# A two-layer interaction network on Trainium2: the VectorE and TensorE loop reordered, and two of five field groups added on GpSimd

## The chip, the cores and the metric

One Trainium2 chip, one core. The metric is the device time of one execution in microseconds. The kernel before took 2844.2 us in the median of 3 runs (2839.99 to 2844.56). TensorE is the matmul engine (PE in the profile), VectorE is DVE, ScalarE is ACT, GpSimd is POOL, and SyncE (SP) starts the DMAs.

## What is computed

512 samples with 40 fields of 32 channels pass through two layers. Per sample b and channel k each layer forms a 40 x G matrix of products, takes a softmax over its first axis (the 40 fields f), weights it with a third vector, and contracts all of it with a matrix. G is 40 in layer 0 and 200 in layer 1. The first layer's output feeds the second.

```python
for wq, wk, wv, cw in params:            # two layers
    x0_wk, x0_wv, xi_wq = inputs * wk, inputs * wv, res * wq
    phi = einsum('bfk,bgk->bkfg', x0_wk, xi_wq)
    alpha = softmax(phi, axis=2)          # over the 40 fields f
    x = alpha * transpose(x0_wv, (0, 2, 1))[:, :, :, None]
    out = einsum('bkc,cj->bjk', x.reshape(B, K, -1), cw[0])
    outs.append(out); res = out
return concatenate(outs, axis=1).sum(axis=-1)   # sum over k
```

## The kernel before, in words

128 tiles of 4 samples x 32 channels run through a software pipeline. In step t of the loop the second layer works on tiles t, t-1 and t-2, and the first layer prepares tiles t+1 to t+5. Every engine has its own instruction stream, written out by hand, and semaphores couple them. Tiles 4 to 121 run in a hardware loop of two tiles per round; those before and behind it are unrolled. All engines use the same helper `tiles_of`, so their loops turn over at the end of a tile.

Second layer, per tile, in two halves h = 0 and 1. The 40 fields are held as 5 groups (fa = 0 to 4) of 8.
- TensorE makes the exponents in 10 chunks per half (`arg_chunk`, L320) into three PSUM banks; ScalarE takes the exponential of each (`exps`, L508) into E, which holds four half tiles of 5 x 800 elements per partition.
- `sums` (L336) adds E over the fields with products with ones_f: 5 groups x 4 units per half, each fp32 product recorded as two matmuls.
- VectorE takes the reciprocal of a tile's sums (L757) and splits it into three bf16 parts (L761 to L767).
- `spread` (L347) brings the three parts to all partitions: four times per tile (h, p), 6 matmuls each. After each, VectorE multiplies that quarter of E (`normalise`, L772; E lies in SBUF, the factor in PSUM).
- `ksum` (L362, L367) contracts the half tile with v_st into psZ. GpSimd makes v_st (`build_v`, L621). ScalarE copies psZ to zS (`z_copy`, L557), and SP stores it to z_dram, which a last stage multiplies with cw1 (L482).

First layer, on tiles ahead: GpSimd forms the products (`products0` L630, `args0` L638 and L642), VectorE the maximum (`max0`, L715 to L723), ScalarE one exponential of 1600 elements (L513), VectorE sum and reciprocal (L727, L733), GpSimd weights it (`weight0`, L660 and L662), TensorE transposes (L381) and multiplies with cw0 (L389).
The q steps turn the first layer's output into bf16 parts for the second: `q_stage` on VectorE (step 0 L743, step 1 L747 and L748, step 2 L751 and L752; those of steps 1 and 2 read two SBUF operands) alternates with `q_cast` on ScalarE (L539 to L544). `write_q` on SP stores them. `a_rows` (L648, L655) does the like for the field side, once per two tiles, three operations on GpSimd.

The order on each engine is the order in its `body`. On VectorE: reciprocal and parts, normalise (0,0), normalise (0,1), q step 1, max0, q step 2, first-layer sum and reciprocal, normalise (1,0), normalise (1,1), q step 0. On GpSimd: products0, build_v, weight0, args0 (product, then shift).

Of the kernel before, what the change touches and what calls it, by code (L numbers as in the profile page):

```python
# [6 lines left out]
G = J  # L7
# [21 lines left out]
CHUNKS = FA * 2  # L29
ARG_BANK = [0, 1, 2, 0, 1, 2, 0, 1, 2, 1]  # L30
# [19 lines left out]
def cin_kernel(nc, x_rows, x_units, w_rows, wv_units, cw0, cw1, ident_d, sum_f, bcast_k, sum_k, col_mask, diag_m, out):  # L50
# [3 lines left out]
    with ExitStack() as ctx:  # L54
# [29 lines left out]
        E = sb("E", [P, 4, FA, GU * G])  # L84
        a_flat = sb("a_diag", [P, 2 * U * KK * FB * FA], bf16)
# [51 lines left out]
        exp_done = sem("exp_done")  # L137
        sum_done = sem("sum_done")
# [31 lines left out]
        block = ctx.enter_context(nc.Block())  # L170

# [18 lines left out]
        def _(sp):  # L190
# [51 lines left out]
            def body(t, s):  # L242
# [68 lines left out]
        def _(pe):  # L311
            def arg_chunk(n, c, h, s):

                fa, a = divmod(c, 2)
# [14 lines left out]
            def sums(t, h, e):  # L329
                i = 2 * t + h  # L330
                pe.wait_ge(exp_done, (i + 1) * CHUNKS)
                if h == 0 and pos(t):
                    pe.wait_ge(part_step, 4 * t)
                for fa in range(FA):
                    for ul in range(GU):
                        mm = nc.tensor.matmul(psS[32 * ul:32 * ul + 32, 0:G], ones_f[:, h], E[:, e, fa, ul * G:(ul + 1) * G],  # L336
                                              start=h == 0 and fa == 0, stop=h == 1 and fa == FA - 1, skip_group_check=True)
                mm.then_inc(sum_done, 1)

            def spread(t, h, p):  # L340
                i = 2 * t + h
                pe.wait_ge(part_step, 4 * (t + 1))
                if pos(2 * i + p):
                    pe.wait_ge(norm_done, 2 * i + p)
                for j in range(2):
                    for n in range(3):
                        mm = nc.tensor.matmul(psB[:, j * G:(j + 1) * G], bck[:, h, 2 * p + j, :], r_part[:, n, :],  # L347
                                              start=n == 0, stop=n == 2)
# [50 lines left out]
            def body(t, s):  # L399
                T = t + 3  # L400
                s_of[0] = 1 - s
                for h in range(2):
                    n = 2 * t + h
                    e = (2 * s + h) % 4

                    def chunks(*cs):
                        if live(t):
                            for c in cs:
                                arg_chunk(n, c, h, s)

                    if h == 0 and live(t):
                        group_ready(t, s)
                    chunks(0, 1)
                    if h == 0 and live(t + 2):
                        l0_ksum(t + 2)
                    chunks(2)
                    if h == 0:
                        if live(t - 1):
                            sums(t - 1, 1, (e + 3) % 4)
                        if live(t - 2):  # L420
                            ksum(t - 2, 1, s, (e + 1) % 4)
                        chunks(3, 4, 5)
                        if live(T):
                            l0_transpose(T, 0)
                            l0_transpose(T, 1)
                        if live(t - 1):
                            spread(t - 1, 0, 0)
                        chunks(6)
                        if live(T):
                            l0_transpose(T, 2)  # L430
                            l0_transpose(T, 3)
                        chunks(7)
                        if live(T):
                            l0_product(T, 0, 2)
                        chunks(8)
                        if live(T):
                            l0_product(T, 2, 4)
                        if live(t - 1):
                            spread(t - 1, 0, 1)
                        chunks(9)  # L440
                        if live(T):
                            l0_product(T, 4, 5)
                    else:
                        if live(t):
                            sums(t, 0, (e + 3) % 4)
                        if live(t - 1):
                            ksum(t - 1, 0, 1 - s, (e + 1) % 4)
                            spread(t - 1, 1, 0)
                        chunks(3, 4, 5)
                        if live(T):  # L450
                            l0_product(T, 5, 7)
                        chunks(6)
                        if live(T):
                            l0_product(T, 7, 9)
                        chunks(7)
                        if live(T):
                            l0_product(T, 9, 11)
                        chunks(8)
                        if live(T):
                            l0_product(T, 11, NCH0)  # L460
                        chunks(9)
                        if live(t - 1):
                            spread(t - 1, 1, 1)

            def between(t):
                if t == FIRST:
                    pe.wait_ge(loaded, 16 * N_CONST)
                if t == 0:
                    pe.wait_ge(bck_ready, 1)

            tiles_of(pe, body, between)
# [3 lines left out]
            pe.wait_ge(loaded_cw1, 48)  # L475
            for n in range(B // P):
# [398 lines left out]
```

## Time and profile of the kernel before

| | |
|---|---|
| Median of the runs | 2844.2 us (2839.99 to 2844.56, 3 runs) |
| The profiled execution | 2851.44 us, span of its instructions 2849.5 us |
| Mean granted TensorE clock | 0.984 of 2.4 GHz |
| Busy: TensorE, VectorE, ScalarE, GpSimd | 2702.4, 2107.5, 1877.5, 1899.0 us |

The busy times are shares of the same span; an engine that is busy 67% of it is idle for the rest, somewhere. Where that idle time lies within a tile is what the views in order of time tell. Matmuls overlap, so their starts are compared, not their durations.

### The profile page before, as it was taken

Reading aid. Unit: us, or ns where it says so; the run is one execution under the profiler, and the core shown is the slowest. Engines: PE = TensorE matmul, PEld = TensorE weight load, DVE = VectorE, ACT = ScalarE, POOL = GpSimd, SP = SyncE. Lnnn points to the kernel's source line nnn. Section 1 sums busy time; section 2 is a strip of 40 time slices with the busy share of each in tenths; the row PEclk is TensorE's granted clock in tenths of the full one; section 3 lists DMA queues with packets and bytes.
Section 4 is the critical chain, followed back from the end, with each engine's and each line's share of the span. In section 5 each row is a group of like instructions: output and inputs, shape, how many; then the busy total and the mean of one; then the engine's idle time right before and its main releaser. Section 6 shows DMA issues by size and latency. Waiting matters only on the chain.

```text
span 2849.5 us, 103040 instructions
## 1 busy us (share of the span) xinstructions
PE 2702.4 (95%) x34688; PEld 2206.9 (77%) x34688; DVE 2107.5 (74%) x2697; ACT 1877.5 (66%) x4353; POOL 1899.0 (67%) x1353
## 2 busy tenths in 40 slices
PE   3899999999999999999999999999999999999679
PEld 3678787878777878787787778787878787887479
DVE  4678887888777878787878778787878787876500
ACT  2677777776767676767676767676777777775322
POOL 6777777777777777777777776767676767673000
PEclk8999999999999999999999999999999999999889
DMA  5222222222222222222222222222222222223494
GB/s 155 67 57 54 54 54 55 54 54 53 56 53 54 53 55 54 57 50 57 52 59 48 60 49 60 48 61 48 61 47 61 48 61 47 60 54 85 89 168 86
DMA packets 418487, 177.96 MB, mean 62 GB/s; under 512 B 338771, under 2 KB 417683, under 8 KB 417811
## 3 DMA queue, kind: packets, MB, share of 16 engines
q1 hardware_dynamic: 418442, 177.34, 27.5%
q8 instruction: 31, 0.51, 0.1%
q14 instruction: 14, 0.11, 0.0%
HBM read 96.39 MB, written 80.77 MB: 62 GB/s over the span
## 4 chain that ended last, share of the span: by engine, by line
PE 80%; ACT 8%; issue 6%; SPq 2%; DMA 2%; DVE 1%; POOL 1%; ACTq 0%; DVEq 0%; POOLq 0%
PE psM L389 18%; PE psS L336 16%; PE psA L320 14%; PE psZ L362 12%; PE psB L347 8%; ACT E L508 5%; ACT y0T L519 3%; PE psZ L482 3%; PE psM L381 3%; PE psZ L367 3%; PE psM L395 2%; PE psM L492 1%; DMA cw_sb<-cw 1%; SPq L270 1%; SPq L213 1%
## 5 line engine op out<-in xcount | busy, mean ns | idle before, releaser
L508 ACT ACTIVATE E<-psA 128x400 f32<-128x400 f32 x2560 | 1174.2, 507 | 527.0 <-PE psA L320 513.0
L772 DVE TENSOR_TENSOR E<-E,psB 128x2000 f32<-128x2000 f32 x512 | 1138.3, 2223 | 360.9 <-PE psB L347 360.9
L320 PE MATMUL psA<-q_st,a_diag 128*128 128x200 bf16 x5120 | 746.7, 252 | 24.0 <-ACT E L508 13.6
L389 PE MATMUL psM<-cw_sb,y0T 124*128 124x200 f32 (+1 forms) x3328 | 732.9, 341 | 0.0
L660 POOL TENSOR_TENSOR arg<-arg,rec 128x1600 f32<-128x1600 f32 x128 | 368.5, 2879 | 452.3 <-DVE rec L733 452.3
L320 PEld LDWEIGHTS psA<-q_st,a_diag 128*128 128x128 bf16 x5120 | 510.2, 119 | 158.2 <-ACT E L508 65.4
L389 PEld LDWEIGHTS psM<-cw_sb,y0T 124*128 124x128 f32 (+1 forms) x3328 | 534.5, 192 | 0.3 <-ACT y0T L519 0.2
L336 PE MATMUL psS<-E,ones_f 128*32 128x200 f32 x10240 | 491.1, 337 | 0.1
L662 POOL TENSOR_TENSOR arg<-arg,s 128x1600 f32<-128x1600 f32 x128 | 467.4, 3651 | 10.0
L336 PEld LDWEIGHTS psS<-E,ones_f 128*32 128x32 f32 x10240 | 306.6, 110 | 122.2 <-issue 0.6
L362 PE MATMUL psZ<-E,v_st 128*32 128x200 f32 x8192 | 396.1, 334 | 5.0 <-DVE E L772 5.0
L642 POOL TENSOR_TENSOR arg<-arg,m 128x1600 f32<-128x1600 f32 x128 | 368.7, 2881 | 21.4 <-POOL arg L638 20.2
L347 PE MATMUL psB<-r_part,bck 128*128 128x200 bf16 x3072 | 352.2, 251 | 26.9 <-DVE E L772 11.1
L638 POOL TENSOR_TENSOR arg<-s 128x1600 f32<-128x1600 f32 x128 | 369.6, 2888 | 0.1
L347 PEld LDWEIGHTS psB<-r_part,bck 128*128 128x128 bf16 x3072 | 245.6, 98 | 128.7 <-issue 94.5
L362 PEld LDWEIGHTS psZ<-E,v_st 128*32 128x32 f32 x8192 | 266.2, 110 | 88.4 <-DVE E L772 6.6
L381 PE MATMUL psM<-ident,arg 128*124 128x128 f32 (+1 forms) x1664 | 257.1, 282 | 63.8 <-DMA cw_sb<-cw 31.3
L727 DVE TENSOR_REDUCE sum<-arg 128x40 f32<-128x1600 f32 x128 | 232.9, 1820 | 85.7 <-ACT arg L513 85.7
L519 ACT COPY y0T<-psM 124x512 f32<-124x512 f32 (+1 forms) x512 | 248.7, 521 | 64.5 <-PE psM L381 64.4
L621 POOL TENSOR_TENSOR v_st<-big,wv_mask 128x256 f32<-128x256 f32 (+1 forms) x512 | 220.9, 464 | 59.3 <-PE psZ L367 59.3
L381 PEld LDWEIGHTS psM<-ident,arg 128*124 128x124 f32 (+1 forms) x1664 | 186.8, 141 | 94.1 <-ACT y0T L519 39.0
L757 DVE RECIPROCAL psS<-psS 128x200 f32<-128x200 f32 x128 | 181.3, 1417 | 59.7 <-PE psS L336 59.7
(47 smaller groups left out, 1971.9 us busy)
## 6 DMA issues: line engine op xcount, KB each, us to landing
q_st<-q_parts SPq DMA_DIRECT2D x256, 200.0 KB, 3.6
a_diag<-a_parts SPq DMA_DIRECT2D x2048, 3.8 KB
q_parts<-q_out SPq DMA_DIRECT2D x128, 250.0 KB, 2.0
E<-z_dram SPq DMA_DIRECT2D x16, 1000.0 KB, 12.3
q_parts<-q_out SPq DMA_DIRECT2D x128, 100.0 KB, 2.0
z_dram<-zS SPq DMA_DIRECT2D x512, 25.0 KB, 1.6
z_dram<-zS SPq DMA_DIRECT2D x512, 12.5 KB, 1.4
q_parts<-q_out SPq DMA_DIRECT2D x128, 50.0 KB, 1.8
```

The costliest lines, as they stand in the source:

```text
L320: mm = nc.tensor.matmul(psA[:, bank, j * G:(j + 1) * G], a_diag[:, s, u, :, fa], q_st[:, s, u, :], start=True, stop=True)
L336: mm = nc.tensor.matmul(psS[32 * ul:32 * ul + 32, 0:G], ones_f[:, h], E[:, e, fa, ul * G:(ul + 1) * G], start=h == 0 and fa == 0, stop=h = ...
L347: mm = nc.tensor.matmul(psB[:, j * G:(j + 1) * G], bck[:, h, 2 * p + j, :], r_part[:, n, :], start=n == 0, stop=n == 2)
L362: nc.tensor.matmul(psZ[32 * fa:32 * fa + 32, a * G:(a + 1) * G], v_st[:, s, unit(h, ul), fa, :], E[:, e, fa, ul * G:(ul + 1) * G], start=h ...
L381: mm = nc.tensor.transpose(psM[0:n, bank, (c - lo) * P:(c - lo + 1) * P], arg0[:, s_of[0], c * CH0:c * CH0 + n], ident[:])
L389: mm = nc.tensor.matmul(psM[:, 0, 0:J], y0T[0:n, c, :], cw0_sb[0:n, c, :], start=i == 0, stop=i == NCH0 - 1)
L508: nc.scalar.activation(E[:, e, c // 2, (c % 2) * 2 * G:(c % 2 + 1) * 2 * G], psA[:, ARG_BANK[c], 0:2 * G], ACT.Exp).then_inc(exp_done, 1)
L638: nc.gpsimd.tensor_tensor(a3, s0[:, s, 0].unsqueeze(2).to_broadcast((P, F, F)), s0[:, s, 1].unsqueeze(1).to_broadcast((P, F, F)), ALU.mult ...
L642: nc.gpsimd.tensor_tensor(a3, a3, m0[:].unsqueeze(2).to_broadcast((P, F, F)), ALU.subtract).then_inc(arg0_done, 1)
L660: nc.gpsimd.tensor_tensor(a3, a3, rec0[:].unsqueeze(2).to_broadcast((P, F, F)), ALU.mult).then_inc(norm0_done, 1)
L662: nc.gpsimd.tensor_tensor(a3, a3, s0[:, s, 2].unsqueeze(1).to_broadcast((P, F, F)), ALU.mult).then_inc(y0_done, 1)
L772: v.tensor_tensor(x, x, psB[:, 0:2 * G].unsqueeze(1).to_broadcast((P, FA, 2 * G)), ALU.mult).then_inc(norm_done, 1)
```

## The change

- `sums`: TensorE adds groups 0, 1 and 2 from E and a fourth operand E34, in which GpSimd has added groups 3 and 4 (`pair_sum`, one operation of 800 elements per half). FA_ORDER lets the chunks of groups 3 and 4 come first, so that the pair sum can start after 4 of the 10 exponentials. TensorE waits for pair_done before the fourth group.
- `spread` takes the parts one after the other, and the first spread of a tile waits for each part by itself.
- On VectorE q step 1 moves between the parts and normalise (0,0), q step 2 between the two normalise operations of the first half. z_copy moves from ScalarE to VectorE, behind normalise (0,1). ScalarE does q_cast step 1 where z_copy was.
- On GpSimd pair_sum(t, 1) stands ahead of weight0, pair_sum(t+1, 0) between the product and the shift of args0.
- TensorE's loop is turned: `head` holds a tile's work up to chunk 6 of the second half, `rest` what remains, and the hardware loop turns over between them.
- On SP write_q goes ahead of store_z. TensorE waits for z_copied before the last stage.

```diff
+FA_ORDER = (3, 4, 0, 1, 2)
+        E34 = sb("E34", [P, 2, GU * G])
+        pair_done = sem("pair_done")
+        def turned_tiles_of(engine, head, rest, between):
+            head(FIRST, FIRST % 2)
...
+            with engine.Fori(LOOP0 // 2, LOOP1 // 2) as pair:
+                for s in range(2):
+                    rest(pair * 2 + s, s)
+                    head(pair * 2 + s + 1, 1 - s)
...
+                if live(t + 2):
+                    write_q(t + 2, s)
                 if live(t - 2):
                     store_z(t - 2, s, t + 2 if s == 0 and not isinstance(t, int) else None)
-                if live(t + 2):
-                    write_q(t + 2, s)
...
-                fa, a = divmod(c, 2)
+                fa, a = FA_ORDER[c // 2], c % 2
...
-                for fa in range(FA):
+                for fa in range(4):
+                    if fa == 3:
+                        pe.wait_ge(pair_done, i + 1)
                     for ul in range(GU):
-                        mm = nc.tensor.matmul(psS[32 * ul:32 * ul + 32, 0:G], ones_f[:, h], E[:, e, fa, ul * G:(ul + 1) * G],
-                                              start=h == 0 and fa == 0, stop=h == 1 and fa == FA - 1, skip_group_check=True)
+                        x = E[:, e, fa, ul * G:(ul + 1) * G] if fa < 3 else E34[:, h, ul * G:(ul + 1) * G]
+                        mm = nc.tensor.matmul(psS[32 * ul:32 * ul + 32, 0:G], ones_f[:, h], x,
+                                              start=h == 0 and fa == 0, stop=h == 1 and fa == 3, skip_group_check=True)
...
-                pe.wait_ge(part_step, 4 * (t + 1))
                 if pos(2 * i + p):
                     pe.wait_ge(norm_done, 2 * i + p)
-                for j in range(2):
-                    for n in range(3):
+                for n in range(3):
+                    if h == 0 and p == 0:
+                        pe.wait_ge(part_step, 4 * t + (1, 3, 4)[n])
+                    for j in range(2):
...
@@ ScalarE
-                        if live(t - 2):
-                            z_copy(t - 2, s)
+                        if live(t + 2):
+                            q_cast(t + 2, s, 1)
...
                     else:
-                        if live(t + 2):
-                            q_cast(t + 2, s, 1)
                         if live(t + 4):
                             exp0(t + 4, s)
...
@@ GpSimd
+            def pair_sum(t, h, e):
+                i = 2 * t + h
+                pool.wait_ge(exp_done, CHUNKS * i + 4)
+                if pos(i - 1):
+                    pool.wait_ge(sum_done, i - 1)
+                nc.gpsimd.tensor_tensor(E34[:, h], E[:, e, 3], E[:, e, 4], ALU.add).then_inc(pair_done, 1)
...
+                if live(t):
+                    pair_sum(t, 1, 2 * s + 1)
                 if live(t + 4):
                     weight0(t + 4, s)
                 if s == 0 and live(t + 4):
                     a_rows(t + 4, 2)
                 if live(t + 5):
-                    args0(t + 5, 1 - s)
+                    args0_product(t + 5, 1 - s)
+                if live(t + 1):
+                    pair_sum(t + 1, 0, 2 * (1 - s))
+                if live(t + 5):
+                    args0_shift(t + 5, 1 - s)
...
@@ VectorE
+            def z_copy(T, s):
+                dve.wait_ge(z_done, 2 * T + 2)
+                if pos(T - 1):
+                    dve.wait_ge(z_stored[s], 16 * Z_DMAS * (T // 2))
+                v.tensor_copy(zS[:, s], psZ[:, 0:2 * G]).then_inc(z_copied, 1)
...
                     reciprocal(t - 1)
-                    normalise(t - 1, 0, 0, 2 * (1 - s))
-                    normalise(t - 1, 0, 1, 2 * (1 - s))
                 if live(t + 2):
                     q_stage(t + 2, s, 1)
+                if r:
+                    normalise(t - 1, 0, 0, 2 * (1 - s))
+                if live(t + 2):
+                    q_stage(t + 2, s, 2)
+                if r:
+                    normalise(t - 1, 0, 1, 2 * (1 - s))
+                if live(t - 2):
+                    z_copy(t - 2, s)
                 if live(t + 5):
                     max0(t + 5, 1 - s)
                 if s == 0 and live(t + 4):
                     a_bounds(t + 4)
-                if live(t + 2):
-                    q_stage(t + 2, s, 2)
```

## Rows read from the trace of the kernel before

**Rows 1.** The page: busy time and share of each engine; the chain that ended last, by engine; the exponentials' group.

```profile
PE 2702.4 (95%) x34688; PEld 2206.9 (77%) x34688; DVE 2107.5 (74%) x2697; ACT 1877.5 (66%) x4353; POOL 1899.0 (67%) x1353
...
PE 80%; ACT 8%; issue 6%; SPq 2%; DMA 2%; DVE 1%; POOL 1%; ACTq 0%; DVEq 0%; POOLq 0%
...
L508 ACT ACTIVATE E<-psA 128x400 f32<-128x400 f32 x2560 | 1174.2, 507 | 527.0 <-PE psA L320 513.0
```

**Rows 2.** TensorE in order of time: start, us, engine, line, operation, tiles, count, idle before.

```profile
1397.69 0.69 PE L347 MATMUL psB<-r_part,bck 128*128 128x200 bf16 x6
1398.21 0.54 PE L320 MATMUL psA<-q_st,a_diag 128*128 128x200 bf16 x4
...
1399.22 1.92 PE L336 MATMUL psS<-E,ones_f 128*32 128x200 f32 x40
...
1407.73 0.68 PE L347 MATMUL psB<-r_part,bck 128*128 128x200 bf16 x6
...
1409.65 1.91 PE L336 MATMUL psS<-E,ones_f 128*32 128x200 f32 x40
1411.37 1.54 PE L362 MATMUL psZ<-E,v_st 128*32 128x200 f32 x32
...
1413.71 0.68 PE L320 MATMUL psA<-q_st,a_diag 128*128 128x200 bf16 x6
...
1417.85 0.69 PE L347 MATMUL psB<-r_part,bck 128*128 128x200 bf16 x6
1418.69 0.54 PE L320 MATMUL psA<-q_st,a_diag 128*128 128x200 bf16 x4 [0.15 <-ACT E L508]
```

**Rows 3.** Line of the reciprocal: durations in ns, first and last start in us.

```profile
L757 DVE RECIPROCAL psS<-psS x128: 1409/1417/1417, 101.9 to 2680.1; 128x200 f32<-128x200 f32 x128
```

**Rows 4.** VectorE in order of time, the same tile.

```profile
1403.95 0.37 DVE L767 TENSOR_TENSOR r_part<-psS,r_part 128x200 bf16<-128x200 f32 x1
...
1408.45 2.24 DVE L772 TENSOR_TENSOR E<-E,psB 128x2000 f32<-128x2000 f32 x1 [1.03 <-PE psB L347]
1410.60 0.42 DVE L747 SCALAR_TENSOR_TENSOR qf<-qf,amn 128x200 f32<-128x200 f32 x1
...
1418.58 2.24 DVE L772 TENSOR_TENSOR E<-E,psB 128x2000 f32<-128x2000 f32 x1 [0.79 <-PE psB L347]
```

**Rows 5.** GpSimd in order of time, the same tile.

```profile
1402.18 0.35 POOL L655 TENSOR_TENSOR a_row<-a_row,a_part 128x80 f32<-128x80 f32 x1
...
1408.37 0.44 POOL L630 TENSOR_TENSOR s<-big,w_sb 128x120 f32<-128x120 f32 x1
1408.77 1.73 POOL L621 TENSOR_TENSOR v_st<-big,wv_mask 128x256 f32<-128x256 f32 x4
1415.78 2.88 POOL L660 TENSOR_TENSOR arg<-arg,rec 128x1600 f32<-128x1600 f32 x1 [5.29 <-DVE rec L733]
1418.74 3.65 POOL L662 TENSOR_TENSOR arg<-arg,s 128x1600 f32<-128x1600 f32 x1
```

**Rows 6.** VectorE in order of time, start-up, 57 to 66 us.

```profile
58.15 2.17 DVE L747 SCALAR_TENSOR_TENSOR qf<-qf,amn 128x200 f32<-128x200 f32 x1 [0.79 <-ACT qf L540]
60.24 3.71 DVE L748 TENSOR_TENSOR qf<-qf,q_out 128x200 f32<-128x200 f32 x1
```

**Rows 7.** GpSimd in order of time, start-up, the same stretch.

```profile
57.22 2.87 POOL L660 TENSOR_TENSOR arg<-arg,rec 128x1600 f32<-128x1600 f32 x1 [2.47 <-DVE rec L733]
60.17 3.56 POOL L662 TENSOR_TENSOR arg<-arg,s 128x1600 f32<-128x1600 f32 x1
```

**Rows 8.** Line of the first q step: durations in ns, first and last start.

```profile
L747 DVE SCALAR_TENSOR_TENSOR qf<-qf,amn x128: 419/420/3709, 43.0 to 2632.6; 128x200 f32<-128x200 f32 x128
```

**Rows 9.** ScalarE in order of time, the same tile as TensorE's.

```profile
1414.08 1.72 ACT L508 ACTIVATE E<-psA 128x400 f32<-128x400 f32 x4 [0.67 <-PE psA L320]
```

**Rows 10.** Windows at the end: us, TensorE busy, granted clock, DMA share, GB/s.

```profile
2684.00:2688.00 4.00, 0.68 (x6) 0.99 0.42 158
2688.00:2692.00 4.00, 2.69 (x35) 0.50 1.00 183
```

More of the change, by code:

```diff
@@ L170, in cin_kernel @@
         block = ctx.enter_context(nc.Block())
+        def turned_tiles_of(engine, head, rest, between):
+            head(FIRST, FIRST % 2)
+            for t in range(FIRST, LOOP0):
+                rest(t, t % 2)
+                between(t)
+                head(t + 1, (t + 1) % 2)
+            with engine.Fori(LOOP0 // 2, LOOP1 // 2) as pair:
+                for s in range(2):
+                    rest(pair * 2 + s, s)
+                    head(pair * 2 + s + 1, 1 - s)
+            for t in range(LOOP1, END):
+                rest(t, t % 2)
+                between(t)
+                if t + 1 < END:
+                    head(t + 1, (t + 1) % 2)
         def tiles_of(engine, body, between=None):
@@ L397, in _, with chunks, head @@
             s_of = [0]
-            def body(t, s):
+            def chunks(t, s, h, *cs):
+                if live(t):
+                    for c in cs:
+                        arg_chunk(2 * t + h, c, h, s)
+            def head(t, s):
                 T = t + 3
                 s_of[0] = 1 - s
[L402 to L419, printed above, removed]
-                        if live(t - 2):
[L421 to L463, printed above, removed]
@@ new lines, in head @@
+                if live(t):
+                    group_ready(t, s)
+                chunks(t, s, 0, 0, 1)
+                if live(t + 2):
+                    l0_ksum(t + 2)
+                chunks(t, s, 0, 2)
+                if live(t - 1):
+                    sums(t - 1, 1, (2 * s + 3) % 4)
+                if live(t - 2):
+                    ksum(t - 2, 1, s, (2 * s + 1) % 4)
+                chunks(t, s, 0, 3, 4, 5)
+                if live(T):
+                    l0_transpose(T, 0)
+                    l0_transpose(T, 1)
@@ new lines, in head @@
+                if live(t - 1):
+                    spread(t - 1, 0, 0)
+                chunks(t, s, 0, 6)
+                if live(T):
+                    l0_transpose(T, 2)
+                    l0_transpose(T, 3)
+                chunks(t, s, 0, 7)
+                if live(T):
+                    l0_product(T, 0, 2)
+                chunks(t, s, 0, 8)
+                if live(T):
+                    l0_product(T, 2, 4)
+                if live(t - 1):
+                    spread(t - 1, 0, 1)
@@ new lines, in head @@
+                chunks(t, s, 0, 9)
+                if live(T):
+                    l0_product(T, 4, 5)
+                chunks(t, s, 1, 0, 1, 2)
+                if live(t):
+                    sums(t, 0, 2 * s)
+                if live(t - 1):
+                    ksum(t - 1, 0, 1 - s, (2 * s + 2) % 4)
+                    spread(t - 1, 1, 0)
+                chunks(t, s, 1, 3, 4, 5)
+                if live(T):
+                    l0_product(T, 5, 7)
+                chunks(t, s, 1, 6)
+                if live(T):
+                    l0_product(T, 7, 9)
@@ L465, in between, with rest @@
+            def rest(t, s):
+                T = t + 3
+                chunks(t, s, 1, 7)
+                if live(T):
+                    l0_product(T, 9, 11)
+                chunks(t, s, 1, 8)
+                if live(T):
+                    l0_product(T, 11, NCH0)
+                chunks(t, s, 1, 9)
+                if live(t - 1):
+                    spread(t - 1, 1, 1)
             def between(t):
@@ L467, in between @@
                     pe.wait_ge(loaded, 16 * N_CONST)
-                if t == 0:
+                if t == -1:
                     pe.wait_ge(bck_ready, 1)
-            tiles_of(pe, body, between)
+            turned_tiles_of(pe, head, rest, between)
             zb = E[:].rearrange("p (n s) a g -> p n (s a g)", n=2)
             pe.wait_ge(loaded_cw1, 48)
+            pe.wait_ge(z_copied, TILES)
             for n in range(B // P):
```

17 lines of the change are left out of this document (8 added, 9 removed).

## The prediction

> **What bounds the kernel now.** I read the page first: TensorE is busy 95% of the span, and the chain of work that ended last lies on it for 80% [rows 1]. The other engines have time to spare on average. So the next view is one tile of TensorE in order of time. Let S be the start of a tile's first group of softmax sums (1399.22 in rows 2). The reader should see there that a group begins where the work before it ends, with 0.15 us of idle time marked in the whole stretch. The period is read from the reciprocal, once per tile: (2680.1 - 101.9)/127 = 20.30 us [rows 3]. Then comes what the other engines do at those moments. VectorE has the reciprocal split into parts by 1404.32, S+5.10, and normalises the first half in two pieces, the second from 1408.45 [rows 4]; its q steps (L747, L748, L751, L752) run behind that, from 1410.60. GpSimd is idle at just that time: its four v_st operations end at 1410.50 and weight0 starts at 1415.78, 5.3 us later [rows 5]. That coincidence decides the case, as the last view shows.
>
> **Two engines on one another's path.** In the start-up, where the order is not yet settled, L747 and L748 meet a GpSimd operation. L747 starts at 58.15 while L660 runs (57.22 to 60.09) and ends at 60.32, 0.23 us after it; it takes 2.17 us where 0.42 is usual. L748 starts at 60.24, L662 has begun at 60.17 and ends at 63.73; L748 ends at 63.95, again 0.22 behind, after 3.71 us where 0.36 is usual [rows 6, 7]. L747 itself has taken 3709 ns once, and 420 in the median [rows 8]. By its code L748 waits for nothing. So a VectorE operation that reads two tiles of SBUF stands still while a GpSimd operation that reads SBUF runs, is let in between two GpSimd operations, and the next one waits for the whole next GpSimd operation. The normalise operations (one input in SBUF, one in PSUM) are not touched: the one at 1418.58 runs beside L660 and L662 at its usual 2.24 us [rows 4, 5]. In the loop the q steps keep 0.42 and 0.36 us because GpSimd is idle then.
> The Trainium skill has this as a rule (SBUF — State Buffer, section "Who interferes with whom"): a VectorE instruction with two SBUF inputs contends with a GpSimd instruction that reads SBUF, and whichever is issued second is blocked until the first has finished. By that rule the trace agrees (3.71 for 0.36 us), and it speaks against the new places of the q steps: with it the time is the forecast's below, without it that of rival (a).
>
> **The change part by part.** Times are per tile, for 128 tiles.
> 1. TensorE's sums: 16 instead of 20 products per half. The group takes 1.72 us to the next one (1409.65 to 1411.37, rows 2), so a fifth is 0.34, twice per tile: -0.69.
> 2. Turned loop. From the last spread to the next chunk pass 0.84 us over the loop's end (1417.85 to 1418.69) and 0.52 inside it (1397.69 to 1398.21) [rows 2]. The end now lies behind two products of 0.35 us, where TensorE has work queued. I take the 0.32 per two tiles as gone: -0.16. If the cover fails, 0.
> 3. Spread by parts. It lets the first spread start before the fourth part. Behind it TensorE waits for ScalarE's copies anyway, so I cost it at 0.
> 4. z_copy moves to VectorE, behind the second normalise. ScalarE is not the bound, so what it gains counts nothing. 400 elements from PSUM: a line through 200 elements in 0.37 and 2000 in 2.24 us [rows 4] gives 0.58. ksum of the first half waits for z_copied, and now this ends behind the normalise for which it waits too.
> 5. Pair sums on GpSimd, two per tile, 800 elements with both inputs read in full, as in L662 (1600) and L655 (80): 3.65 and 0.35 us [rows 5] make 0.176 + 0.00217 per element, 1.91 each. The lower end is L660's rate, half of 2.88, 1.44: one of its inputs is broadcast along the row. GpSimd's work rises from 1899.0/128 = 14.8 us per tile [rows 1] to 18.6. Of the 5.3 us of idle time before weight0 little is left. The first pair sum in a body (second half) needs the exps of chunks 0 to 3. Chunk 3 starts at 1413.71, its exp ends at 1414.59 (from 1414.08, with the 507 ns of its group) [rows 1, 9]: 0.88 us. Weight0 starts behind it, 1.91 later, and ends 6.61 later (1415.78 to 1422.39, rows 5). From chunk 3 to the next S are 4.98 us to 1418.69 and 1.01 more (1398.21 to 1399.22), less the 0.16 of point 2: 5.8. So weight0 ends at S + 9.4 - 5.8 = S+3.6. TensorE wants it for its transposes then, no loss. The product follows till S+6.5, the pair sum of the first half till 8.4, the shift till 11.3, products0 (0.44) and v_st (1.73, rows 5) till 13.5.
> 6. The q steps "in waits". Step 1 now stands between the parts and the first normalise, at S + 5.10 - 0.34 = S+4.8, and step 2 between the two normalises. Both lie within GpSimd's unbroken work of point 5. What is queued behind them on VectorE is the normalise, TensorE waits for that in the second spread, and the tile's rest waits on TensorE. By the rows on L747 and L748: L747 stands till the product's end (6.7), L748 till the pair sum's end (8.6). The first normalise ends at 10.8. TensorE is ready for the second spread at 1407.73 - S - 0.34 = 8.2 [rows 2] and waits some 2.7 us. L751 then stands till the shift's end, L752 falls on products0 (0.44), and only then the second normalise runs. Were step 1 unhindered, step 2 would still end behind the shift: the two gates are not added, the last one counts.
> 7. SP: write_q moves ahead of store_z, and the z copy comes later, so store_z and, behind it in the queue, write_a and the next tile's load_a wait longer. load_a has to wait for the tile's last chunk in any case, q_parts is read a tile later, z_dram at the end: 0. If store_z ran past the tile's end, each microsecond of it would eat the slack of load_a first.
> 8. TensorE also waits for pair_done in the midst of the sums. The pair sum of the first half ends at S+8.4, its sums start at S+10; that of the second half ends before weight0, a quarter of a tile ahead: 0.
> Were parts 1 to 5 alone at work the period would be 20.30 - 0.69 - 0.16 = 19.45. To that come some 0.2 where z_copy (0.58) ends behind TensorE's readiness: the second normalise ended at 1410.69, 0.68 ahead of ksum, the sums take 0.34 of that, and the sums' end in front of it does not move the spread. So 19.7.
>
> **The new cycle.** With part 6 the longest loop goes through all engines once per tile: chunk 3 of the second half to the end of its exp 0.88; pair sum 1.91; weight0 6.61; product 2.88 and, behind a pair sum of 1.91, the shift 2.88, both broadcast as L660 is; together 17.07 to the shift's end. Then L752 behind products0, 0.44 + 0.22; second normalise 2.15 (1408.45 to 1410.60); z_copy 0.58; ksum and spread to chunk 3, 2.34 (1411.37 to 1413.71). Sum 22.80. The a_row step behind weight0 (0.35 in every second tile) makes it 23.0. Against 20.30 that is +2.7 us, in the 122 or so tiles in which GpSimd has its full work: +329. The last six gain 0.6 each: -4. The profiled execution took 2851.4 (span 2849.5), so it becomes 3177. The median of the runs lies 7.2 lower: **3170 us**. With pair sums at 1.44 the cycle is 22.1 and the time 3060. With half a microsecond more (a GpSimd operation that itself waits for VectorE, L752 caught by the v_st operations) it is 3230. This is the forecast's own range.
>
> **Rivals.**
> (a) The q steps are not held up in the loop, and the kernel is faster. It needs a GpSimd pause at S+4.8 and again near S+9, or a free pass. For it: only the start-up shows the delay, in a handful of operations. Against it: both overlaps of rows 6 and 7 show it in full, and the pause that point 5 leaves lies near S+14, fixed by the exp of chunk 3. Period 19.7: 0.6 x 128 = 77 less, about 2768; 2730 without the z_copy stall, 2830 if the pair sums push weight0 0.4 us past the transposes. It decides when L748 stays under about 0.5 us. Chance 0.14.
> (b) The blockade, and TensorE's clock besides. At the kernel's end, after 4 us with 0.68 us of work, the clock goes from 2.4 to 1.2 GHz [rows 10]. The new wait of some 2.7 us in each tile comes close to that. One tile in four with 4 us at half clock costs 2 us less 0.4 of slack, 0.4 per tile: 3220. In every tile: 3370. Chance 0.12.
> (c) The blockade costs much less, because VectorE gets in sooner or GpSimd's order settles elsewhere: period 20.8 to 22.1, 2900 to 3060. Chance 0.05.
> (d) Gain and new waits cancel within 0.2%, about what a measurement of this kernel can tell from no change: 0.03.
>
> **How the numbers follow.** Forecast 0.66 (3060 to 3230), (a) 0.14, (b) 0.12, (c) 0.05, (d) 0.03. The range 2980 to 3290 holds the forecast's, most of (b) and of (c), about 0.8. Faster by over 0.2%: 0.14. Within: 0.03. Slower: 0.83.
>
> **What would show it.** L747 and L748 with means near 2 us, L751 and L752 above 0.5; VectorE's operations ending 0.2 us behind a GpSimd operation; TensorE waiting nearly 3 us before each second spread, released by the normalise operation; sums groups of 1.38 us; GpSimd idle only before the second-half pair sum; a period of 23.0. The clock row at 1.00 would speak against (b). If the q steps keep 0.42 and 0.36, the forecast is wrong, and the period should be near 19.7. If pair sums take 1.44, only the size is.

## The result, and the profile after

The changed kernel takes 3282.9 us in the median (3282.06 to 3288.24), against 2844.4 (2839.99 to 2847.76) for the one before: 1.155 times as long, 95% interval 1.153 to 1.157. The forecast was 3170 with a range of 2980 to 3290. The profiled execution has this page; its first rows answer to [rows 1].

```profile
PE 2812.2 (86%) x32640; PEld 2199.2 (67%) x32640; DVE 2688.4 (82%) x2825; ACT 1836.8 (56%) x4225; POOL 2427.9 (74%) x1609
...
PEclk8999999999999999999999999999999999999979
...
PE 57%; DVE 28%; issue 9%; DMA 1%; POOL 1%; SPq 1%; ACT 1%; DVEq 1%; POOLq 0%
...
L371 PE MATMUL psB<-r_part,bck 128*128 128x200 bf16 x3072 | 355.1, 252 | 353.0 <-DVE E L802 352.2
...
L777 DVE SCALAR_TENSOR_TENSOR qf<-qf,amn 128x200 f32<-128x200 f32 x128 | 279.9, 2187 | 3.1 <-ACT qf L563 1.8
...
L778 DVE TENSOR_TENSOR qf<-qf,q_out 128x200 f32<-128x200 f32 x128 | 261.8, 2045 | 0.0
```

TensorE has 2048 matmuls fewer but more busy time, and the chain that ended last now lies on VectorE for 28%, where it was 1%. The last three groups say why: L371 is the spread, which waited 352 us for the normalise operation, and the q steps L777 and L778 (L747 and L748 before) take 2187 and 2045 ns in the mean. Step 2 is L781 and L782 now (L751 and L752 before). In that chain GpSimd has only 1%: this hold-up shows in an operation's duration and not as a wait. The clock row stands at 9 nearly throughout, as before; the clock's falls show only in finer windows below. The reciprocal gives the period, as in [rows 3]:

```profile
L787 DVE RECIPROCAL psS<-psS x128: 1408/1417/1417, 95.6 to 3112.6; 128x200 f32<-128x200 f32 x128
```

(3112.6 - 95.6)/127 = 23.76 us, 3.46 more than before. In the 127 periods that is 439 us, the whole difference. One tile of TensorE in order of time, which answers to [rows 2]; here the sums of a first half start at 1610.11 and those of the second half at 1620.68:

```profile
1607.86 0.69 PE L371 MATMUL psB<-r_part,bck 128*128 128x200 bf16 x6 [2.66 <-DVE E L802]
...
1608.92 1.26 PE L340 MATMUL psA<-q_st,a_diag 128*128 128x200 bf16 x6
1610.11 2.75 PE L359 MATMUL psS<-E,ones_f 128*32 128x200 f32 x32
1612.69 1.53 PE L386 MATMUL psZ<-E,v_st 128*32 128x200 f32 x32
...
1615.01 0.68 PE L340 MATMUL psA<-q_st,a_diag 128*128 128x200 bf16 x6
...
1620.68 1.57 PE L359 MATMUL psS<-E,ones_f 128*32 128x200 f32 x32
1622.06 1.54 PE L386 MATMUL psZ<-E,v_st 128*32 128x200 f32 x32
```

The second spread starts at 1607.86 behind 2.66 us of waiting. Before, no gap of that size was there. Then comes a thing that the waits do not list: from 1610.11 to 1612.69 the first half's sums take 2.58 us, though with 32 matmuls in place of 40 they should take 1.38, as the next group does (1620.68 to 1622.06). VectorE and GpSimd in the same tile answer to [rows 4] and [rows 5]:

```profile
1601.65 2.04 DVE L777 SCALAR_TENSOR_TENSOR qf<-qf,amn 128x200 f32<-128x200 f32 x1
1603.61 2.04 DVE L778 TENSOR_TENSOR qf<-qf,q_out 128x200 f32<-128x200 f32 x1
1605.58 2.22 DVE L802 TENSOR_TENSOR E<-E,psB 128x2000 f32<-128x2000 f32 x1
1607.73 0.89 DVE L781 TENSOR_TENSOR q_out<-qf,q_out 128x200 bf16<-128x200 f32 x1
1608.54 0.51 DVE L782 TENSOR_TENSOR q_out<-qf,q_out 128x200 bf16<-128x200 f32 x1
1608.98 2.23 DVE L802 TENSOR_TENSOR E<-E,psB 128x2000 f32<-128x2000 f32 x1
1611.12 0.56 DVE L808 COPY zS<-psZ 128x400 f32<-128x400 f32 x1
```

```profile
1600.58 2.88 POOL L652 TENSOR_TENSOR arg<-s 128x1600 f32<-128x1600 f32 x1
1603.42 2.02 POOL L686 TENSOR_TENSOR E<-E 128x800 f32<-128x800 f32 x1
1605.40 3.00 POOL L659 TENSOR_TENSOR arg<-arg,m 128x1600 f32<-128x1600 f32 x1
1608.36 0.47 POOL L665 TENSOR_TENSOR a_row<-big,w_sb 128x80 f32<-128x80 f32 x1
...
1615.96 1.90 POOL L686 TENSOR_TENSOR E<-E 128x800 f32<-128x800 f32 x1 [2.62 <-ACT E L531]
1617.81 2.89 POOL L677 TENSOR_TENSOR arg<-arg,rec 128x1600 f32<-128x1600 f32 x1
1620.78 3.65 POOL L679 TENSOR_TENSOR arg<-arg,s 128x1600 f32<-128x1600 f32 x1
```

Read the two against each other. L652 (the product) ends at 1603.46; L777 starts at 1601.65 and ends at 1603.69. The pair sum ends at 1605.44; L778 ends at 1605.65. The shift ends at 1608.40; L781 ends at 1608.62. Each VectorE operation with two SBUF inputs ends 0.2 us behind the GpSimd operation beside it, whatever its own work, as in [rows 6, 7]. L782 falls on the small operation at 1608.36. Only then does the second normalise start, at 1608.98. GpSimd's only long pause in the tile is the one ahead of the pair sum at 1615.96, from 1611.04 on, with one operation of 0.34 us in it. Last, the granted clock of TensorE in windows of the same tile (us, busy, granted clock, DMA share, GB/s):

```profile
1606.00:1607.00 1.00, 0.00 (x0) 1.00 0.50 91
...
1608.00:1609.00 1.00, 1.00 (x11) 1.00 0.00 0
1609.00:1610.00 1.00, 0.94 (x7) 0.59 0.04 14
1610.00:1611.00 1.00, 1.00 (x14) 0.50 0.99 347
...
1612.00:1613.00 1.00, 1.00 (x21) 0.71 0.12 26
```

The wait ends at 1607.86 and the clock is still whole after it. A mean of 0.59 from 1609 to 1610 puts its fall to half, 1.2 GHz, at about 1609.2, with TensorE fully busy again. It stays there till about 1612.6, some 3.4 us, and the sums lie in that stretch.

### The profile page after: what moved, and what is told of

Same layout as the page of the kernel before. It is cut to its first block, busy times and chain, and to the rows that moved or that the text cites. A ratio compares the mean times of both kernels' runs of the same rounds, so it can differ in the third digit from the quotient of the medians.

```text
span 3280.5 us, 99779 instructions
## 1 busy us (share of the span) xinstructions
PE 2812.2 (86%) x32640; PEld 2199.2 (67%) x32640; DVE 2688.4 (82%) x2825; ACT 1836.8 (56%) x4225; POOL 2427.9 (74%) x1609
## 3 DMA queue, kind: packets, MB, share of 16 engines
q1 hardware_dynamic: 418442, 177.34, 23.8%
## 4 chain that ended last, share of the span: by engine, by line
PE 57%; DVE 28%; issue 9%; DMA 1%; POOL 1%; SPq 1%; ACT 1%; DVEq 1%; POOLq 0%
PE psS L359 15%; PE psA L340 12%; PE psM L413 11%; DVE E L802 9%; DVE qf L778 8%; PE psB L371 7%; DVE psS L787 5%; PE psZ L386 5%; PE psZ L505 3%; DVE psS L793 1%; DVE r_part L791 1%; DVE r_part L795 1%; PE psM L419 1%; PE psZ L391 1%; ACT E L531 1%
## 5 line engine op out<-in xcount | busy, mean ns | idle before, releaser
L686 POOL TENSOR_TENSOR E<-E 128x800 f32<-128x800 f32 x256 | 499.1, 1950 | 528.5 <-ACT E L531 528.5
L340 PE MATMUL psA<-q_st,a_diag 128*128 128x200 bf16 x5120 | 806.2, 266 | 10.0 <-ACT E L531 3.8
L371 PE MATMUL psB<-r_part,bck 128*128 128x200 bf16 x3072 | 355.1, 252 | 353.0 <-DVE E L802 352.2
L340 PEld LDWEIGHTS psA<-q_st,a_diag 128*128 128x128 bf16 x5120 | 530.7, 121 | 155.5 <-ACT E L531 61.2
L371 PEld LDWEIGHTS psB<-r_part,bck 128*128 128x128 bf16 x3072 | 255.0, 98 | 437.0 <-DVE E L802 391.1
L359 PE MATMUL psS<-E,ones_f 128*32 128x200 f32 x8192 | 532.9, 417 | 0.1
L359 PEld LDWEIGHTS psS<-E,ones_f 128*32 128x32 f32 x8192 | 291.3, 136 | 187.7 <-issue 37.9
L659 POOL TENSOR_TENSOR arg<-arg,m 128x1600 f32<-128x1600 f32 x128 | 383.4, 2996 | 0.8 <-DVE m L753 0.6
L652 POOL TENSOR_TENSOR arg<-s 128x1600 f32<-128x1600 f32 x128 | 369.2, 2884 | 0.1
L386 PEld LDWEIGHTS psZ<-E,v_st 128*32 128x32 f32 x8192 | 249.3, 112 | 125.3 <-DVE E L802 36.2
L777 DVE SCALAR_TENSOR_TENSOR qf<-qf,amn 128x200 f32<-128x200 f32 x128 | 279.9, 2187 | 3.1 <-ACT qf L563 1.8
L778 DVE TENSOR_TENSOR qf<-qf,q_out 128x200 f32<-128x200 f32 x128 | 261.8, 2045 | 0.0
```

Of the source, the lines that this page charges most:

```text
L340: mm = nc.tensor.matmul(psA[:, bank, j * G:(j + 1) * G], a_diag[:, s, u, :, fa], q_st[:, s, u, :], start=True, stop=True)
L386: nc.tensor.matmul(psZ[32 * fa:32 * fa + 32, a * G:(a + 1) * G], v_st[:, s, unit(h, ul), fa, :], E[:, e, fa, ul * G:(ul + 1) * G], start=h ...
L659: nc.gpsimd.tensor_tensor(a3, a3, m0[:].unsqueeze(2).to_broadcast((P, F, F)), ALU.subtract).then_inc(arg0_done, 1)
L686: nc.gpsimd.tensor_tensor(E34[:, h], E[:, e, 3], E[:, e, 4], ALU.add).then_inc(pair_done, 1)
L778: v.tensor_tensor(r, q, q_out[:, s, 2, :], ALU.subtract).then_inc(q_steps, 1)
```

## The experiments

Where no interval is given (the first four kernels and the one without pair sums) a kernel was executed once.

**Where does the loss come from?** Three kernels isolate the q steps' places, undo them, or change what the q steps read.

The kernel before, with the q steps and the second cast alone moved:

```diff
                 if r:
                     reciprocal(t - 1)
-                    normalise(t - 1, 0, 0, 2 * (1 - s))
-                    normalise(t - 1, 0, 1, 2 * (1 - s))
                 if live(t + 2):
                     q_stage(t + 2, s, 1)
+                if r:
+                    normalise(t - 1, 0, 0, 2 * (1 - s))
+                if live(t + 2):
+                    q_stage(t + 2, s, 2)
+                if r:
+                    normalise(t - 1, 0, 1, 2 * (1 - s))
...
                             z_copy(t - 2, s)
+                        if live(t + 2):
+                            q_cast(t + 2, s, 1)
```

> The kernel before, with one part of the change alone: q steps 1 and 2 and the second q cast stand where the change puts them, nothing else is changed. Theory (a VectorE operation with two SBUF inputs stands still while a GpSimd operation runs): the steps begin 5.1 us after the first sums group, within the product and the shift of args0, so the first normalise starts some 2 to 3 us late, part of it is made up since GpSimd has pauses here; period 21.3 to 22.5 us against 20.3, about 2980 us (2940 to 3120), L747 and L748 with means over 1 us. Rival (the loss comes from the pair sums or z_copy): the time stays at 2845 within 1%, and L747 and L748 at 0.42 and 0.36 us.

Measured: 3077.9 us, beside 2846.4 for the kernel before on the same chip. Period (2906.6 - 97.6)/127 = 22.1. VectorE, then GpSimd, in order of time:

```profile
1612.05 2.86 DVE L747 SCALAR_TENSOR_TENSOR qf<-qf,amn 128x200 f32<-128x200 f32 x1
1614.83 0.60 DVE L748 TENSOR_TENSOR qf<-qf,q_out 128x200 f32<-128x200 f32 x1
```

```profile
1611.80 2.88 POOL L642 TENSOR_TENSOR arg<-arg,m 128x1600 f32<-128x1600 f32 x1 [0.17 <-POOL arg L638]
1614.64 0.57 POOL L630 TENSOR_TENSOR s<-big,w_sb 128x120 f32<-128x120 f32 x1
```

TensorE's second spread in the same tile waits too:

```profile
1617.64 0.69 PE L347 MATMUL psB<-r_part,bck 128*128 128x200 bf16 x6 [2.00 <-DVE E L772]
```

With no pair sum in the kernel, L747 stands through nearly the whole shift and ends 0.23 us after it. L748 gets through behind products0. So moving these operations costs 231 us by itself. The rival falls. Both steps had been expected at over 1 us in the mean: L747 has 2.61, but L748 only 0.65. The time lies in the upper half of what was expected, as L747 meets the shift at its start and not in its midst. The clock does not fall here, although TensorE waits 2.00 us in this tile and 1.8 in the mean: it is granted at 1.00 from 400 to 2800 us.

The changed kernel, with the q steps back at their old places (behind the second normalise and z_copy; the second cast in the second half again):

```diff
                 if r:
                     normalise(t - 1, 0, 0, 2 * (1 - s))
-                if live(t + 2):
-                    q_stage(t + 2, s, 2)
-                if r:
                     normalise(t - 1, 0, 1, 2 * (1 - s))
                 if live(t - 2):
                     z_copy(t - 2, s)
+                if live(t + 2):
+                    q_stage(t + 2, s, 1)
                 if live(t + 5):
                     max0(t + 5, 1 - s)
                 if s == 0 and live(t + 4):
                     a_bounds(t + 4)
+                if live(t + 2):
+                    q_stage(t + 2, s, 2)
```

> The changed kernel with one part undone: q steps 1 and 2 and the second cast stand at their old places behind the second normalise and z_copy. Theory: they meet only the end of the shift, products0 and the short v_st operations (0.5 us each), so 0.1 to 0.8 us of delay each in place of 2 us, and nothing of TensorE waits for them directly; period 20 to 20.8, about 2850 us (2780 to 2900). The clock stays at 1.00. Rival (GpSimd's added work or z_copy on VectorE is the cause): over 3100.

Measured: 2884.1 us (2846.4 before). The groups:

```profile
L371 PE MATMUL psB<-r_part,bck 128*128 128x200 bf16 x3072 | 352.5, 251 | 88.0 <-DVE E L802 87.5 <-DVE r_part L795 0.4
...
L777 DVE SCALAR_TENSOR_TENSOR qf<-qf,amn 128x200 f32<-128x200 f32 x128 | 70.2, 548 | 1.6 <-ACT qf L563 1.6
...
L778 DVE TENSOR_TENSOR qf<-qf,q_out 128x200 f32<-128x200 f32 x128 | 67.6, 528 | 0.0
```

The q steps are down to 0.55 and 0.53 us and 399 of the 437 us are gone. The largest wait that is left is the spread's 88 us, in front of a tile's last spread: VectorE now carries z_copy and the q steps ahead of the first layer's sum and the third normalise. All that GpSimd was given stays in this kernel, so GpSimd's added work does not cost the 438 us by itself. Nor do the q steps' new places: alone they cost 231. The rest comes only where both meet. There L778 stands through a GpSimd operation too, the pair sum, and the clock falls.

The changed kernel, in which the four operations read one SBUF input and one from PSUM:

```diff
-  v.scalar_tensor_tensor(out=m, in0=q, scalar=amn[:, bass.ds(T, 1)], in1=m, op0=ALU.mult, op1=ALU.max).then_inc(q_steps, 1)
-  v.tensor_tensor(r, q, q_out[:, s, 2, :], ALU.subtract).then_inc(q_steps, 1)
+  v.scalar_tensor_tensor(out=m, in0=q, scalar=amn[:, bass.ds(T, 1)], in1=psS[:, 256:256 + G], op0=ALU.mult, op1=ALU.max).then_inc(q_steps, 1)
+  v.tensor_tensor(r, q, psS[:, 256:256 + G], ALU.subtract).then_inc(q_steps, 1)
...
-  v.tensor_tensor(q_out[:, s, 1, :], m, q_out[:, s, 0, :], ALU.subtract).then_inc(q_steps, 1)
-  v.tensor_tensor(q_out[:, s, 4, :], r, q_out[:, s, 3, :], ALU.subtract).then_inc(q_steps, 1)
+  v.tensor_tensor(q_out[:, s, 1, :], m, psS[:, 256:256 + G], ALU.subtract).then_inc(q_steps, 1)
+  v.tensor_tensor(q_out[:, s, 4, :], r, psS[:, 256:256 + G], ALU.subtract).then_inc(q_steps, 1)
```

> The changed kernel, all instructions at their places, but the second SBUF input of L777, L778, L781 and L782 (the four operations of q steps 1 and 2) is read from psS in PSUM instead; the values of the q parts are thereby wrong, and TensorE's first-half sums wait for the steps. Theory of two SBUF inputs: the four keep 0.36 to 0.45 us, the period falls to about 19.8, 2780 us (2740 to 2850), clock 1.00 in the loop. Rival (any VectorE operation at that place is delayed, or its waits are the cause): the same 3280 within 3%.

Measured: 2779.2 us, period (2610.3 - 94.9)/127 = 19.81. VectorE, then GpSimd:

```profile
1603.43 0.42 DVE L780 SCALAR_TENSOR_TENSOR qf<-qf,amn,psS 128x200 f32<-128x200 f32 x1
1603.77 0.35 DVE L781 TENSOR_TENSOR qf<-qf,psS 128x200 f32<-128x200 f32 x1
```

```profile
1602.67 2.88 POOL L655 TENSOR_TENSOR arg<-s 128x1600 f32<-128x1600 f32 x1
```

The same operations at the same places, in the midst of the product, take 0.42 and 0.35 us. Besides the memory of one input only little was changed: psS is filled once at the start, and the first half's sums wait for the q steps as well. The q parts are wrong in this kernel, so it measures time alone. It is the second SBUF input that makes the operations stand. The Trainium skill (SBUF — State Buffer, "Who interferes with whom") has that a VectorE instruction with at most one SBUF input, outside the two-port modes, does not contend with GpSimd; the trace agrees with 0.42 and 0.35 us.

**What does the clock cost?** The changed kernel with TensorE's wait cut in two by 12 products:

```diff
+                if live(t - 1) and live(t + 2):
+                    pe.wait_ge(q_steps, Q_STEPS * (t + 2) + 3)
+                    for _ in range(12):
+                        nc.tensor.matmul(psS[:, 0:G], bck[:, 0, 0, :], r_part[:, 0, :], start=True, stop=True, skip_group_check=True)
                 if live(t - 1):
                     spread(t - 1, 0, 1)
```

> The changed kernel with 12 bf16 products into free columns of psS, whose result nobody reads, ahead of the second spread; they wait for the end of q step 1 and so lie in TensorE's wait of 2.7 us, which they cut in two. Theory that the clock's fall after that wait costs 0.7 us per tile on top of the blockade: the clock stays near 1.00, the first-half sums group takes 1.4 in place of 2.6 us, period 23.0, about 3190 us (3150 to 3225). Rival (the clock's fall lies beside other work or is not due to the wait): 3270 or more.

Measured: 3201.6 us, period (3029.9 - 97.5)/127 = 23.09. L460 are the added products:

```profile
1610.02 1.21 PE L460 MATMUL psS<-r_part,bck 128*128 128x200 bf16 x12 [0.50 <-DVE qf L782]
1612.17 0.69 PE L371 MATMUL psB<-r_part,bck 128*128 128x200 bf16 x6 [0.94 <-DVE E L806]
...
1614.10 1.56 PE L359 MATMUL psS<-E,ones_f 128*32 128x200 f32 x32
1616.14 1.56 PE L386 MATMUL psZ<-E,v_st 128*32 128x200 f32 x32 [0.48 <-DVE zS L812]
```

The wait of 2.66 us is now 0.50 and 0.94 with work between; the granted clock of the span rises from 0.924 to 0.986, and the sums take 1.56 us before the wait at ksum. Work that nobody needs makes the kernel 81 us faster, 0.67 us per tile. Part of what the clock gives back goes at once into another wait: ksum now waits 0.48 us for z_copy (L812), which the slow sums had covered.

**Can the hold-up be avoided with the whole result?** Step 1 is written so that each operation reads one SBUF input, with psS as the other side; psS is free between the reciprocal's parts and the next sums.

```diff
-Q_STEPS, Q_CASTS = 5, 4
+Q_STEPS, Q_CASTS = 7, 4
...
+                if h == 0 and live(t + 2):
+                    pe.wait_ge(q_steps, Q_STEPS * (t + 3))
...
-                    v.scalar_tensor_tensor(out=m, in0=q, scalar=amn[:, bass.ds(T, 1)], in1=m, op0=ALU.mult, op1=ALU.max).then_inc(q_steps, 1)
-                    v.tensor_tensor(r, q, q_out[:, s, 2, :], ALU.subtract).then_inc(q_steps, 1)
...
+                    pm, pr = psS[:, 0:G], psS[:, 256:256 + G]
+                    v.tensor_scalar(pm, q, amn[:, bass.ds(T, 1)], None, ALU.mult).then_inc(q_steps, 1)
+                    v.tensor_copy(pr, q).then_inc(q_steps, 1)
+                    dve.wait_ge(q_steps, at + 2)
+                    v.tensor_tensor(pm, pm, m, ALU.max).then_inc(q_steps, 1)
+                    dve.wait_ge(q_steps, at + 3)
+                    v.tensor_tensor(pr, pr, q_out[:, s, 2, :], ALU.subtract).then_inc(q_steps, 1)
```

> The changed kernel with the q steps of one SBUF input each and the full result: step 1 makes its product and a copy of q into psS in PSUM (free between the reciprocal's parts and the next sums) and goes on from there, four operations in place of two; ScalarE's second casts and step 2 read psS. Theory: none stands behind GpSimd; step 1 is 0.6 to 0.7 us longer than in the run with one PSUM input (2779 us, period 19.8), of which about half is hidden, period 20.1, 2815 us (2780 to 2850), so 1% faster than the kernel before. Rival (copies and scaled copies out of SBUF are held up as well): over 3000.

Measured: 2796.6 us, 0.982 of the kernel before (0.981 to 0.984), period 19.89. Two more operations cost 17 us against the kernel with one PSUM input (2779.2 us); the expectation had allowed 36. TensorE at the first half's sums:

```profile
1617.24 1.57 PE L361 MATMUL psS<-E,ones_f 128*32 128x200 f32 x32
1618.91 1.56 PE L388 MATMUL psZ<-E,v_st 128*32 128x200 f32 x32
```

From the sums to ksum pass 1.67 us, where 1.38 are needed. This 0.3 is the wait for z_copy, which ends at 1618.76. The next kernel moves it:

```diff
+                if live(t - 2):
+                    z_copy(t - 2, s)
                 if live(t + 2):
                     q_stage(t + 2, s, 2)
                 if r:
                     normalise(t - 1, 0, 1, 2 * (1 - s))
-                if live(t - 2):
-                    z_copy(t - 2, s)
```

> As the run before, and z_copy stands between the first normalise and q step 2, where VectorE waits for ScalarE's casts. Theory (z_copy behind the second normalise delays ksum by 0.2 to 0.3 us per tile): 25 to 35 us less than that run. Rival (the stall only hides another): the same within 0.3%.

Measured: 2763.5 us, 0.9705 of the kernel before (0.969 to 0.972), 33 us less than without the move, as expected. Together with its twin below (2762.9 us) this is the fastest kernel of the study, 3% ahead of the kernel before. Its q step 1 on VectorE:

```profile
1611.47 0.43 DVE L783 TENSOR_SCALAR psS<-qf,amn 128x200 f32<-128x200 f32 x1
1611.81 0.36 DVE L784 COPY psS<-qf 128x200 f32<-128x200 f32 x1
1612.08 0.36 DVE L786 TENSOR_TENSOR psS<-psS,qf 128x200 f32<-128x200 f32 x1
1612.35 0.36 DVE L788 TENSOR_TENSOR psS<-psS,q_out 128x200 f32<-128x200 f32 x1
```

**What is the turned loop worth?** Both kernels with TensorE's loop turning over at the tile's end:

```diff
-            turned_tiles_of(pe, head, rest, between)
+            def whole(t, s):
+                head(t, s)
+                rest(t, s)
+
+            tiles_of(pe, whole, between)
```

> As the run with one SBUF input per q step, with TensorE's loop turning over at the tile's end as in the kernel before. Theory (the turn saves 0.32 us per two tiles): 59 rounds of 0.32, 19 us more (10 to 25). Rival (the gap is filled by another wait): the same within 5 us.

Measured: 2796.7 us against 2796.6 turned. The expected 19 us do not show; the theory falls here.

> The kernel of 2763 us (q steps of one SBUF input, z_copy early) with TensorE's loop not turned. Theory: without the early z_copy the gap of 0.32 us at the loop's end lay beside ksum's wait for z_copied, so the turn brought nothing; with that wait gone it shows: 59 rounds of 0.1 to 0.32, 6 to 19 us more. Rival (TensorE's gap at the loop's end is hidden by VectorE's chain in any case): the same within 4 us.

Measured: 2762.9 us (0.971, 0.970 to 0.972) against 2763.5. The time is again the rival's. The last spread and the next sums in this kernel, at two tiles' ends:

```profile
1606.84 0.68 PE L373 MATMUL psB<-r_part,bck 128*128 128x200 bf16 x6
...
1608.57 1.56 PE L361 MATMUL psS<-E,ones_f 128*32 128x200 f32 x32
...
1626.60 0.69 PE L373 MATMUL psB<-r_part,bck 128*128 128x200 bf16 x6
...
1628.21 1.57 PE L361 MATMUL psS<-E,ones_f 128*32 128x200 f32 x32
```

One interval is 1.73 us and the other 1.61. In the kernel before they were 1.84 (1417.85 to 1419.69) and 1.53 [rows 2]. So most of the gap is gone without the turn. That the spread lost one of its two waits may be why; no run isolates it. The 0.1 that is left, 7 us in 59 rounds, does not show in the time. That VectorE's chain hides it, as the rival has it, is not shown.

**What are the pair sums worth?** The kernel of 2796.6 us without them:

```diff
-                for fa in range(4):
-                    if fa == 3:
-                        pe.wait_ge(pair_done, i + 1)
+                for fa in range(FA):
...
-                if live(t):
-                    pair_sum(t, 1, 2 * s + 1)
...
-                if live(t + 1):
-                    pair_sum(t + 1, 0, 2 * (1 - s))
```

> As the run with one SBUF input per q step, without the pair sums: TensorE sums all five groups, GpSimd adds none. Theory (a pair sum saves 0.34 us of TensorE, whose work sets the period once nothing is held up): 0.69 per tile more, less what waits it hides, 2815 + 60 to 90. Rival (GpSimd's 1.9 us twice per tile cost more than they save): faster than the run with pair sums.

Measured: 2841.3 us, 45 more, a little under the expected 60 to 90; 20.29 us is its period, that of the kernel before. So with nothing held up the pair sums bring 0.40 us of the 0.69 per tile. Most of the rest went into the wait for z_copy, 0.26 per tile by the run that moves it. This kernel without pair sums has that wait covered by its longer sums: ksum follows them after 1.72 us, with no wait.

**The simple repair.** The kernel of 2884 us, with the q steps at their old places, and z_copy ahead of the second normalise:

```diff
                 if r:
                     normalise(t - 1, 0, 0, 2 * (1 - s))
+                if live(t - 2):
+                    z_copy(t - 2, s)
+                if r:
                     normalise(t - 1, 0, 1, 2 * (1 - s))
-                if live(t - 2):
-                    z_copy(t - 2, s)
```

> The changed kernel with the q steps at their old places (2884 us) and z_copy moved ahead of the second normalise. Theory: z_copy's 0.5 us leaves the chain second normalise, q steps, first-layer sum, third normalise, for which TensorE's last spread waits 0.6 us, so up to 0.5 us per tile: 2825 us (2815 to 2860). Rival (the third normalise is bound by ScalarE's exponential of the first layer, not by VectorE's order): less than 15 us gained.

Measured: 2865.6 us, 1.007 of the kernel before (1.006 to 1.009), 18.5 less than with z_copy behind. This lies between theory and rival. The theory's reason is not what gave the gain: the spread's waiting did not shrink but rose, from 87.5 to 105.6 us. What was gained lies at ksum of the first half, which follows its sums after 1.38 us in place of 1.66. Two of this kernel's rows, L778 with two SBUF inputs and L748 of the first layer's maximum:

```profile
1619.76 0.79 DVE L778 TENSOR_TENSOR qf<-qf,q_out 128x200 f32<-128x200 f32 x1
...
1620.69 0.65 DVE L748 TENSOR_SCALAR t<-s,s0m 128x40 f32<-128x40 f32 x1
```

In the mean L777, L778 and L748 take 709, 684 and 519 ns here, against 548, 528 and 396 in the kernel that it is derived from (2884 us). Coming earlier, they meet more of GpSimd's last long operation and its small ones. That this is what lengthens the spread's wait is likely, but no run isolates it.

## Why the prediction was right, and where it was off

- **The hold-up** (point 6). It was taken from two rows of the start-up and said to return in every tile. It did: L777, once L747, takes 2187 ns ("near 2") and L778, once L748, 2045; L781 and L782, once L751 and L752, take 904 and 572 ("above 0.5"); the wait at the second spread is 2.66 us ("some 2.7"). The run with one PSUM input shows the cause: 2779.2 against 3282.9 us.
- **The new cycle of 23.0 us.** With the clock kept up it measures 23.09. Term by term in the trace after: chunk 3 to pair sum 0.95 (0.88), pair sum 1.90 here and 1.95 in the mean (1.91), weight0 6.62 (6.61), product 2.88, shift 3.00 (2.88), which itself is held up by L778's end. The cycle from the shift's end to the second normalise is 0.58 (0.66).
- **The clock, rival (b), was mis-sized in its chance and in its price.** I gave it 0.12 and took one tile in four as its usual case. The record points to every tile: the mean granted clock is 0.93 in each stretch of 400 us from 400 to 2800, and half a clock for 3.4 us in 23.8 makes 0.93. The price for every tile had been put at 1.6 us and is 0.67. The slow time lasts 3.4 us and not 4, and of what a whole clock gives back 0.48 us goes into the wait for z_copy, as the filled kernel shows; the remainder is not separated. The kernel without the clock's fall took 3201.6, 1% over the forecast of 3170; the fall adds 81. The forecast's own range, 3060 to 3230, does not hold the result; the full range does, and only by 7 us. That is partly luck: what happened is (b) in every tile, which had been put at 3370 us, outside the range, and the result lies inside because that price was more than twice too high.
- **The turned loop** (point 2) failed: -0.16 per tile was predicted, nothing was measured, in two pairs of kernels. The gap in [rows 2] was real in the kernel before, but in the kernel of the later pair that is not turned only 0.12 of its 0.31 us is left. Why it went is open.
- **z_copy** (point 4): some 0.2 us of waiting at ksum was predicted; moving it gave 33 us, 0.26 per tile. It does not show in the changed kernel itself, where the slow sums hide it.
- **Sums and pair sums** (points 1 and 5): the group takes 1.38 in place of 1.72 us. Of the 0.69 per tile 0.40 is measured; 0.26 more meets the z_copy wait.
- **Rival (a)**, no hold-up: 2768 was worked out and 2779 measured when the hold-up was taken away. So the other parts of the change were priced within 11 us in sum, with the turned loop's missing gain in it.
- **Points 7 and 8**: in the loop TensorE has no wait for a DMA or for pair_done.

## What to carry to other kernels

Before an operation of VectorE is moved, look at what GpSimd does at its new time: an operation with two SBUF inputs costs there what is left of GpSimd's operation, and the idle time of VectorE that it was to fill is no cover. Where it must lie there, let one input come from PSUM, even at the price of an extra operation. A new wait on TensorE of a few microseconds should be priced twice, once as a wait and once for the clock that may fall behind it, as it did after 2.66 us here and not after 2.00; filling such a wait with products that nobody needs can pay.

## What the runs showed that was not expected

The clock fell more than a microsecond after the wait was over, in the midst of full work, and the slow stretch of some 3.4 us hit the fp32 sums. The Trainium skill (TensorE: Matmul & The Clock Gate, "Part 1: The HAM clock gate") has that an idle array is set back to 1.2 GHz; the trace agrees, with 2.66 us of waiting in front. Waits of 0.50 and 0.94 us with 12 products between left it at 2.4 GHz, and so did the wait of 2.00 us in the kernel with the q steps alone moved.

GpSimd is delayed in turn, if little: its shift takes 3.00 us beside L778's end and 2.88 elsewhere. And not only operations with two SBUF inputs are held up. L748, a scaling of 40 elements from SBUF to SBUF, took 0.65 us beside GpSimd's small operations; in the trace after its median is 245 ns and its longest 2652. The Trainium skill (SBUF — State Buffer, "Who interferes with whom") names copies and scalings that run in a two-port mode as a second kind that contends. The longer durations of L748 agree with that; in which mode it ran no trace shows. The scaling and the copy from SBUF into PSUM of the fastest kernel, L783 and L784, were free, 0.43 and 0.36 us in the midst of a GpSimd operation.
